# Other slots for a chunk's extra work, and unread matmuls in two gaps of TensorE

## The diff under test

The tables of slots are changed, and some get a form of their own for chunk 0 (the first of the pair). Chunk 0's pairs are made and summed in other slots, and the splits of the first layer's weights come later in it. The load of `xb` is issued after the pairs' loads. TensorE gets matmuls whose result nobody reads: six after the second first-layer matmul, four after the last one of stage 0, and ten in front of the last `g_sum`. The last `g_sum` waits for the high part alone before its first two matmuls.

```diff
--- before.py
+++ after.py
@@ -54,31 +54,32 @@
 
 ND = len(dve_fields(0))
 
-DVE_AHEAD = {35: 0, 37: 1}
-DVE_PAIRS = {5: 2, 7: 3, 14: 4, 17: 5}
-PE_PAIRS = {5: 0, 10: 1, 15: 2, 19: 3, 25: 4, 29: 5, 30: NT}
-ACT_FORMS = {1: 1, 11: 2, 24: 0}
+DVE_AHEAD = ({37: 0, 38: 1}, {27: 0, 31: 1})
+DVE_PAIRS = {4: 2, 6: 3, 15: 4, 18: 5}
+PE_PAIRS = {4: 0, 7: 1, 15: 2, 18: 3, 26: 4, 30: 5, 31: NT}
+ACT_FORMS = ({34: (1, 0), 39: (1, 1)}, {11: (0, 2), 24: (1, 0), 36: (1, 1)})
 PE_G = 1
-PE_LAYER2 = {14 + n: range(5 * n, min(5 * n + 5, F)) for n in range(8)}
-DVE_FIRST = {7: ((1, 0), (1, 1), (1, 2)), 9: ((1, 3), (1, 4), (1, 5), (1, 6))}
-PE_FIRST = {8: ((1, 0), (1, 1), (1, 2)), 9: ((1, 3), (1, 4), (1, 5), (1, 6))}
-DVE_FIRST.update({11 + t: ((2, t),) for t in range(NZ)})
-PE_FIRST.update({12 + t: ((2, t),) for t in range(NZ)})
-DVE_FIRST.update({25 + t: ((3, t),) for t in range(NT)})
+PE_LAYER2 = {15 + n: range(5 * n, min(5 * n + 5, F)) for n in range(8)}
+DVE_FIRST = {5: tuple((1, t) for t in range(NZ)), 10: ((2, 0), (2, 1)), 11: ((2, 2),), 13: ((2, 3), (2, 4)),
+             14: ((2, 5), (2, 6))}
+PE_FIRST = {9: tuple((1, t) for t in range(NZ)), 12: ((2, 0), (2, 1)), 13: ((2, 2),), 14: ((2, 3),), 15: ((2, 4),),
+            16: ((2, 5), (2, 6))}
+DVE_FIRST.update({24 + t: ((3, t),) for t in range(NT)})
 PE_FIRST.update({27 + t: ((3, t),) for t in range(NZ)})
-ACT_REST = (27, 2)
+ACT_REST = (27, 16)
 FINE = (0, 1, 2, 3, 4, 5)
-ACT_FINE = {39: 0, 2: 1, 9: 2, 12: 3, 18: 4, 21: 5}
-DVE_FINE = {0: 0, 4: 1, 10: 2, 15: 3, 20: 4, 24: 5}
-SPLIT_FIRST = {10: 1, 19: 2}
+ACT_FINE = ({38: 0, 39: 1}, {7: 2, 9: 3, 18: 4, 22: 5, 30: 0, 37: 1})
+DVE_FINE = ({39: 0}, {2: 1, 10: 2, 13: 3, 21: 4, 25: 5, 33: 0})
+SPLIT_FIRST = {10: 1, 18: 2}
+ACT_W0, DVE_W0 = 22, 33
 ACT_O0 = 3 * NQ + 3
 DVE_O0 = 3 * NQ + 5
-ACT_Y2 = 22
+ACT_Y2 = 23
 ACT_WEIGHTS = {0: (3,), 1: (4, 5, 6), 2: (7,), 3: (8, 9)}
 DVE_WEIGHTS = {2: 6, 5: 9}
 ACT_SUM = 5
 ACT_COPY = 3
-ACT_X = (22, 12)
+ACT_X = (22, 25)
 
 
 STARTS = {c * BPC + a // 128: st for st, (c, a, e) in enumerate(STAGES)}
@@ -277,15 +278,15 @@
                     sp.dma_start(xb0[:, a // S:e // S, :],
                                  xr[0:REST, cols].rearrange("p (k s) -> p k s", s=S)).then_inc(rest_in[st], 16)
                     return
-                if c >= 2:
-                    sp.wait_ge(zr_ready, c - 1)
-                sp.dma_start(xb[:, :], xr[:, cols]).then_inc(xb_in, 16)
                 for t in range(NT):
                     k = t // 2
                     sp.wait_ge(z_ready, made(st - 1, 2 * k + 1))
                     if t % 2 == 0:
                         sp.dma_start(xa[:, k, :], xq[:, k, cols]).then_inc(xa_in[k], 16)
                     sp.dma_start(xs[:, t, :], xp[:, t, cols]).then_inc(xs_in[t], 16)
+                if c >= 2:
+                    sp.wait_ge(zr_ready, c - 1)
+                sp.dma_start(xb[:, :], xr[:, cols]).then_inc(xb_in, 16)
 
             def load_rows(c):
 
@@ -387,9 +388,9 @@
                     low_sum(b - 1)
                 if b == 0 or b == 3:
                     low_x(b // 3, n + 1)
-                elif b % BPC == 1 and 0 < b // BPC < NCH - 1:
+                elif b % BPC == 3 and 0 < b // BPC < NCH - 1:
                     low_x(b // BPC + 1, n + 1)
-                if b % BPC == 0 and 0 < b // BPC < NCH - 1:
+                if b % BPC == 2 and 0 < b // BPC < NCH - 1:
                     low_rest(b // BPC + 1, n + 1)
                 for k in range(2, len(act_groups(b))):
                     pool.wait_ge(t_ready, 4 * b + k + 1)
@@ -526,19 +527,20 @@
                     if c == 0 and slot in ACT_WEIGHTS:
                         for k in ACT_WEIGHTS[slot]:
                             high_weights(k)
-                    if c == 0 and slot == 5:
+                    if c == 0 and slot == ACT_W0:
                         act.wait_ge(w0_ready, 3)
                         act.activation(w0r[:, :], w0s[0:RK, NT, :], ACT.Copy).then_inc(w0h_ready, 1)
                         for k, t in enumerate(FINE):
                             act.activation(w0fh[:, k, :], w0s[:, t, :], ACT.Copy).then_inc(w0h_ready, 1)
-                    ahead = LEAD + c + 1 + (slot >= 3 * NQ)
-                    if slot in ACT_FINE and LEAD + 1 < ahead <= LEAD + NCH - 1:
-                        high_pairs(ahead, ACT_FINE[slot])
-                    if slot in ACT_FORMS or c == 0 and slot == 34:
-                        k = ACT_FORMS.get(slot, 0) if c else 0
-                        form = LEAD + c + 1 + (k == 0)
-                        if (c or slot == 34) and LEAD + 1 < form < LEAD + NCH:
-                            copy_form(form, k)
+                    if slot in ACT_FINE[c > 0]:
+                        t = ACT_FINE[c > 0][slot]
+                        ahead = c + 1 + (t < 2)
+                        if ahead < NCH:
+                            high_pairs(LEAD + ahead, t)
+                    if slot in ACT_FORMS[c > 0]:
+                        ahead, k = ACT_FORMS[c > 0][slot]
+                        if c + 1 + ahead < NCH:
+                            copy_form(LEAD + c + 1 + ahead, k)
                     if slot == ACT_REST[c > 0] and c + 1 < NCH:
                         high_rest(c + 1)
                     if q == ACT_COPY and b >= 2:
@@ -654,7 +656,7 @@
                 dve.wait_ge(xn_in[c % 2], (c // 2 + 1) * 16)
                 for slot in range(SLOTS):
                     if c == 0:
-                        if slot == 13:
+                        if slot == DVE_W0:
                             dve.wait_ge(w0h_ready, 1 + len(FINE))
                             for k, t in enumerate(FINE):
                                 dve.tensor_tensor(w0fl[:, k, :], w0s[:, t, :], w0fh[:, k, :].bitcast(f32), ALU.subtract)\
@@ -669,10 +671,13 @@
                             split_low(SPLIT_FIRST[slot])
                     elif slot in DVE_PAIRS and c + 1 < NCH:
                         make_pairs(LEAD + c + 1, DVE_PAIRS[slot])
-                    if slot in DVE_AHEAD and c + 2 < NCH:
-                        make_pairs(LEAD + c + 2, DVE_AHEAD[slot])
-                    if c and slot in DVE_FINE and c + 1 < NCH:
-                        low_pairs(LEAD + c + 1, DVE_FINE[slot])
+                    if slot in DVE_AHEAD[c > 0] and c + 2 < NCH:
+                        make_pairs(LEAD + c + 2, DVE_AHEAD[c > 0][slot])
+                    if slot in DVE_FINE[c > 0]:
+                        t = DVE_FINE[c > 0][slot]
+                        ahead = c + 1 + (t < 1)
+                        if ahead < NCH:
+                            low_pairs(LEAD + ahead, t)
                     if slot == DVE_O0 and c + 1 < NCH:
                         split_low(LEAD + c + 1)
                     b, q = c * BPC + slot // NQ, slot % NQ
@@ -766,13 +771,18 @@
             def g_sum(b):
 
                 c, k = b // BPC, b % BPC
-                pe.wait_ge(o1l_ready, b + 1)
+                if b < NB - 1:
+                    pe.wait_ge(o1l_ready, b + 1)
+                else:
+                    pe.wait_ge(o1h_ready, NB)
                 if k == 0:
                     pe.wait_ge(xd_in[c % 2], (c // 2 + 1) * 16 * GB)
                 xh, xl = (xd[:, c % 2, a, k, :, :].rearrange("p b f -> p (b f)") for a in range(2))
                 dst = place("g", b, min(b + 2, NB - 1))[:, 0:GB * FX]
                 pe.matmul(dst, o1h[:, :], xh, start=True, stop=False)
                 pe.matmul(dst, o1h[:, :], xl, start=False, stop=False)
+                if b == NB - 1:
+                    pe.wait_ge(o1l_ready, NB)
                 pe.matmul(dst, o1l[:, :], xh, start=False, stop=True).then_inc(g_summed, 1)
 
             def layer2(k, fields):
@@ -790,9 +800,18 @@
                 if fields[-1] == F - 1:
                     mm.then_inc(y2_summed, 1)
 
+            def keep_clock(to, rows, by, n):
+
+                for _ in range(n):
+                    pe.matmul(to, rows, by, start=True, stop=True)
+
+            idle = p_p[RING - 1][:, 0:2 * S], w0s[:, 0, :], w0s[:, 0:2, :].rearrange("p t s -> p (t s)")
             for t in range(NZ):
                 pe.wait_ge(w0_ready, 1 if t < 2 else 2 if t < 4 else 3)
                 layer0(0, t)
+                if t == 1:
+                    keep_clock(*idle, 6)
+            keep_clock(*idle, 4)
             for c in range(NCH):
                 for slot in range(SLOTS):
                     b, q = c * BPC + slot // NQ, slot % NQ
@@ -808,6 +827,7 @@
                         g_sum(b - 2)
                     if b == NB - 1 and q == NQ - 1:
                         g_sum(b - 1)
+            keep_clock(o0_p[:, :], o0h[:, 0, 0:S], w1h[:, 0:4, :].rearrange("p i s -> p (i s)"), 10)
             g_sum(NB - 1)
             pe.wait_ge(g_ready, NB)
             consumed(*LENT[-1])
```

## The program it belongs to

```python
x0 = x
xk = x
for idx, s in enumerate([128, 128, 128]):
    fk = fields[idx]                      # 39, 128, 128
    w = weights[idx].reshape(39, fk, s)
    out = jnp.einsum('bid,bjd,ijs->bsd', x0, xk, w) + biases[idx][None, :, None]
    outs.append(out)
    xk = out
res = jnp.concatenate(outs[1:], axis=1)
return jnp.sum(res, axis=-1)
```

## Baseline

| What | Value |
|---|---|
| median of three runs | 1189.33 us (1188.09 to 1189.8) |
| the profiled execution, its own time | 1190.69 us |
| the span of its trace | 1188.8 us |
| TensorE matmul (PE) busy | 1160.3 us (98%) |
| VectorE (DVE) busy | 1029.1 us (87%) |
| ScalarE (ACT) busy | 891.0 us (75%) |
| GpSimd (POOL) busy | 920.3 us (77%) |
| chain of work that ended last | PE 91%, DVE 6% |

### Profiler output for the unedited kernel

The page is one execution under the profiler, slowest core; times in us unless marked ns, Lnnn a source line. Parts: engine busy times, 40 slices in busy tenths (PEclk is TensorE's granted clock), DMA queues, the critical chain, the costliest instruction groups (busy, mean ns, idle before and its releaser), DMA issues.

```text
span 1188.8 us, 21161 instructions
## 1 busy us (share of the span) xinstructions
PE 1160.3 (98%) x5161; PEld 941.8 (79%) x5161; DVE 1029.1 (87%) x3263; ACT 891.0 (75%) x2847; POOL 920.3 (77%) x967
## 2 busy tenths in 40 slices
PE   5899999999999999999999999999999999999997
PEld 4678888888887788888888887788888878887786
DVE  5899999999998399999999999299999999999375
ACT  4488888888887288888888888288888888887264
POOL 6478888888888288888888888278888888888365
PEclk9999999999999999999999999999999999999999
DMA  7352243333321222122333221312232332222000
GB/s 210 95 174 71 69 142 92 91 94 95 93 90 24 81 69 76 56 91 93 93 94 94 90 65 36 96 60 57 80 94 91 95 94 90 66 65 64 12 6 3
DMA packets 95391, 96.71 MB, mean 81 GB/s; under 512 B 42944, under 2 KB 56816, under 8 KB 95140
## 3 DMA queue, kind: packets, MB, share of 16 engines
q1 hardware_dynamic: 94116, 94.30, 26.2%
q10 hardware_dynamic: 1152, 1.06, 0.3%
HBM read 89.03 MB, written 1.05 MB: 76 GB/s over the span
## 4 chain that ended last, share of the span: by engine, by line
PE 91%; DVE 6%; issue 1%; ACT 1%; DMA 1%; SPq 0%; DVEq 0%; ACTq 0%
PE p L762 23%; PE p L764 23%; PE p L763 23%; PE p L789 5%; PE o_p L719 3%; PE o_p L720 3%; PE o_p L721 3%; DVE acc L629 3%; PE p L774 1%; PE p L775 1%; PE p L776 1%; DVE z L594 1%; DVE zfl L611 1%; DMA gs<-w 1%; PE o_p L728 1%
## 5 line engine op out<-in xcount | busy, mean ns | idle before, releaser
L629 DVE SCALAR_TENSOR_TENSOR acc<-p,xn,acc 128x128 f32<-128x128 f32 x2564 | 709.0, 343 | 106.8 <-PE p L764 106.1
L477 ACT ACTIVATE tm<-p,xn 128x128 f32<-128x128 f32 x2044 | 585.8, 377 | 132.7 <-PE p L764 124.0
L762 PE MATMUL p<-w1h,o0h 128*128 128x512 f32 (+1 forms) x1280 | 511.7, 400 | 5.7 <-DVE acc L629 2.3
L764 PE MATMUL p<-w1h,o0l 128*128 128x512 f32 (+1 forms) x1280 | 499.8, 390 | 0.0
L763 PE MATMUL p<-w1l,o0h 128*128 128x512 f32 (+1 forms) x1280 | 499.6, 390 | 0.0
L397 POOL TENSOR_TENSOR su<-su,tm 128x512 f32<-128x512 f32 x255 | 346.0, 1357 | 86.6 <-issue 30.6
L762 PEld LDWEIGHTS p<-w1h,o0h 128*128 128x128 f32 x1280 | 241.4, 189 | 64.5 <-DVE acc L629 11.6
L764 PEld LDWEIGHTS p<-w1h,o0l 128*128 128x128 f32 x1280 | 241.3, 189 | 52.6
L763 PEld LDWEIGHTS p<-w1l,o0h 128*128 128x128 f32 x1280 | 241.4, 189 | 49.6 <-issue 1.2
L385 POOL TENSOR_TENSOR su<-tm 128x512 f32<-128x512 f32 x128 | 182.4, 1425 | 102.0 <-ACT tm L477 101.8
L611 DVE TENSOR_TENSOR zfl<-z,zfh 128x512 fp32r<-128x512 f32 x180 | 145.8, 810 | 0.0
(11 more groups left out here) (57 smaller groups left out, 856.4 us busy)
## 6 DMA issues: line engine op xcount, KB each, us to landing
xs<-xp SPq DMA_DIRECT2D x187, 256.0 KB, 4.8
xa<-xq SPq DMA_DIRECT2D x93, 256.0 KB, 4.4
xd<-xe SPq DMA_DIRECT2D x256, 20.0 KB, 2.0
xb<-xr SPq DMA_DIRECT2D x31, 152.0 KB
w2s<-w SPq DMA_DIRECT2D x1, 2496.0 KB, 9.6
xn<-xt SPq DMA_DIRECT2D x31, 78.0 KB, 1.8
gs<-w SPq DMA_DIRECT2D x9, 256.0 KB, 6.2
xs<-xp SPq DMA_DIRECT2D x1, 768.0 KB, 6.7
```

Of the source, the lines that this page charges most:

```text
L477: mul = act.activation(tm[:, k, S * j:S * j + S], p_p[BANK["p", g]][:, S * j:S * j + S], ACT.Copy, scale=xn[:, b // BPC % 2, b % BPC, i:i ...
L629: dve.scalar_tensor_tensor(out=dst, in0=src, scalar=xn[:, b // BPC % 2, b % BPC, i:i + 1], in1=dst if n >= 2 else t0[:, :] if n else b1row ...
L762: pe.matmul(dst, high, wh, start=True, stop=False)
L764: pe.matmul(dst, low, wh, start=False, stop=True).then_inc(p_ready, 1)
```

## Timing with the edit

Faster: a run takes 1.3% less time than it did.

The changed kernel takes 1173.48 us (median of four runs, 1171.97 to 1173.54) against 1188.93 us: a ratio of 0.9867, 95% interval 0.985 to 0.9884. It is faster by 15.45 us, twice what was forecast, and outside the range.

What follows compares the result with a forecast made beforehand. TensorE was taken to set the pace in the middle, so only the two ends could gain: 1189.3 - 5 (start) - 2.6 (end) = 1181.7 us. Predicted 1182 us, range 1178 to 1187 at 8 in 10.

Steps and rivals of the forecast that it cites:

- The middle of the run: Long middle: TensorE, busy 35 of 35 us, sets the pace; the new slots take away no matmul and count nothing.
- The start, 5 us: Start to 67.87 us: unread matmuls and earlier pairs return part of 6.5 us idle and 2.5 us slow clock: 5 us.
- The end, 2.6 us: Run's end: ten unread matmuls keep the clock high, about 2.1 us; two sum matmuls before VectorE's last subtraction, 0.5 us.
- The way to slower: Each of about 30 chunks: late pair or copy stalls TensorE 0.3 us, giving 1195.7 us; chance of slower 0.07.

Runs made afterwards that it cites:

- TensorE's part alone: The kernel before with only the unread matmuls (6, 4 and 10) and the last sum's two matmuls ahead of the low part, slots unchanged: 1187.99 us.

## Afterwards

### Why the prediction was wrong

- **The middle of the run: the step that failed.** The prediction read TensorE's 35.00 busy us in a stretch of 35 as an engine that loses nothing, and so put the moved slots at nothing. The main cause of the result is that TensorE did stall there: 0.23 us at each ordinary chunk's start, about 2.2 us in each of three chunks with third-layer work, and about 0.8 us more in two others. That is 14.5 of the 15.0 us that the middle gained. At the ordinary chunks' start, two pairs and a low split that VectorE made in slots 35 to 37 kept VectorE from reading out a PSUM bank that TensorE wanted next. With those two pairs alone made in slots 27 and 31 the kernel before took 1182.09 instead of 1190.14 us; with the third layer one slot later and the first pair's split earlier as well it took 1175.76 us (against 1190.45 us), and the middle had 14.4 of the 15.0 us. In the chunks with third-layer work only 0.8 of the 2.2 us went with the pairs; the rest stood in waits on ScalarE's copy of the sum over d and on a PSUM bank that VectorE held over the low part of the first pair, which the later kernel took away together. With the pairs put back into the changed kernel, together with the splits and copies that follow them, it took 1201.6 instead of 1173.48 us. The stalls could be read beforehand: the weight loads' waits on VectorE's running sum `acc` were 11.6 us in 34 waits, on the matmuls' own records only 2.3 us in 4. The Trainium skill, Perfetto Trace Analysis, section "Identifying the Most-Contended Engine", says that matmul busy time is not a good measure of how close TensorE is to its limit; this trace agrees, with 100% busy at 33.64 and at 33.42 us a chunk.
- **The start, 5 us: not there.** The forecast was that unread matmuls would raise the clock for the first groups and that earlier pairs would save idle time. The first held (starts 0.23 us apart instead of 0.43; the tenth group started at 21.96 instead of 24.81 us). But no idle time was saved: between 14.34 and 67.87 us TensorE was idle for 7.65 us instead of 6.5. Two waits stand out. At block 1 the new order put eleven multiply-adds and two pairs ahead of VectorE's low split, TensorE waited 3.33 us, and the granted clock from 24 to 36 us was 0.72 (0.86 before, and 1.00 in the trace of the kernel before with only the two pairs moved, whose start is coded as before, so the clock's part is not settled). TensorE caught up behind it and led by 1.7 us, until it waited 1.29 us for a piece of the first layer's weights (`w0r`), whose split the change had moved to the slot of its use. At the first `zr` (the last matmul of a chunk's first layer) 0.3 us was left, which is less than the traces of two kernels with the same start code differ by (61.2 and 60.1 us). With the low split taken three slots earlier block 1 began 1.67 us sooner and the kernel took 1171.06 us; no run moved the split of `w0r` back.
- **The end, 2.6 us: right in kind, 2.0 us in size.** The trace has 2.7 us less from the last `zr` matmul on, of which 0.7 us is only that `zr` now stands one slot later. The last matmuls gave 1.67 us (forecast 2.1), the stretch from the last group to them 0.25 us (forecast 0.5). With TensorE's part alone the end was 2.0 us shorter too, and the kernel took 1187.99 instead of 1190.14 us. The Trainium skill, TensorE: Matmul & The Clock Gate, section "What's actually happening", says that the array is throttled by default and activity releases it; this trace agrees, with a granted clock of 0.73 in the last matmuls after an idle stretch of 2.75 us, and 1.00 when unread matmuls filled most of it.
- **The way to slower**, a piece that comes too late in each chunk, named the right quantity: it was already paid in the kernel before, and the change took it away. It was priced at 0.3 us a chunk; the traces show 0.23 us.

### What to carry to other kernels

A matmul engine that is busy 100% can still stall: compare the period of one matmul that comes once a round with the sum of its columns, and read the waits of the weight loads, whose records here (0.19 us at a distance of 0.23 us) leave a short wait visible. Where the consumers of PSUM have side work, spread it so that no two pieces stand between a bank's result and its last read; in a ring of six banks the stall shows six turns later, at another place than its cause. After moving work for one gap, look at what now stands in front of the next hand-over. And where a mark is used to cut two traces into stretches, make sure that the change has not moved the mark.

### What the runs showed of the hardware

A low split of a pair (`zfl`, 128x512 in float32, both inputs in SBUF) took VectorE 0.68 us where nothing delayed it, but 1.73 us where GpSimd's addition had started 0.10 us earlier. The latter was one of the two single stalls of TensorE in the middle, in the kernel before:

```profile
440.46 1.29 POOL L385 TENSOR_TENSOR su<-tm 128x512 f32<-128x512 f32 x1
440.56 1.73 DVE L611 TENSOR_TENSOR zfl<-z,zfh 128x512 fp32r<-128x512 f32 x1
...
442.35 0.19 PEld L719 LDWEIGHTS o_p<-zfh,w0fh 128*128 128x128 f32 x1 [0.96 <-DVE zfl L611]
```

GpSimd's ends at 441.75 us and VectorE's 0.54 us later, so VectorE seems to have stood until then. In another chunk VectorE came 0.06 us after a start of GpSimd (474.91 and 474.97 us); there the split took 0.68 us and GpSimd's addition 1.91 us. The Trainium skill, SBUF — State Buffer, section "SBUF: two separate sides", says that the two share a port pair held for a whole instruction by whoever starts first, when VectorE has two SBUF inputs; the first case agrees. In the second the order of the recorded starts would have it the other way round, so recorded starts this close do not tell who comes first; why is not shown. Over the whole run the split's mean rose from 810 to 940 ns with the change, and no wait of TensorE on it is left.
